# The first projections of causal attention, moved into the network ahead of it

### What is the reference?

```python
x = x + layernorm(local_attention(layernorm(x)))      # x: 4 x 1024 x 256, 16 heads
x = x + layernorm(gelu_network(layernorm(x)))         # 256 -> 1024 -> 256, weights composed from 32 primitives
x = x + layernorm(causal_attention(layernorm(x)))     # Wq, Wk, Wv, Wo: 256 x 256, ALiBi
x = x + layernorm(ternary_network(layernorm(x)))

def causal_attention(x):                              # per batch and head, head size 16
    q, k, v = x @ Wq.T, x @ Wk.T, x @ Wv.T
    scores = q @ k.T / sqrt(16) - slope * (j - i)
    return softmax(where(j <= i, scores, -inf)) @ v @ Wo.T
```

### Which lines change?

The four weights of causal attention are loaded at the begin of the network's block, turned at the end of step 0 and split. The network's pipeline takes two more units of tokens, 8 and 9, which are the 512-token groups 0 and 1, now as attention's input: they are normed and turned, but not projected up. In steps 8 and 9 eight products make batch 0's queries and keys of them, which are scaled, split and stored to scratch. Attention's block begins with the loads of the constants and of quad 0; its own first norm, transposes, projections and stores are gone. ScalarE now issues its part of quad 0's loads ahead of the constants' copies. The GELU ring and the network's output buffer move into `shared`.

```diff
+        EARLY = [(g, m, half) for g in range(2) for m in range(2) for half in range(KT)]
+        EARLY_BANKS = (2, 3, 2, 3, 2, 3, 4, 5)
...
+            @block.sync
+            def _(sp):
+                for m, name in enumerate(("Wq", "Wk", "Wv", "Wo")):
+                    sp.dma_start(c.raw[:, m], ins["L1_attn_" + name].rearrange("(a p) i -> p a i", p=P))\
+                      .then_inc(c.w_in, 16)
+                for i, (g, m, half) in enumerate(EARLY):
+                    for part, tile in enumerate((c.part_hi, c.part_lo)):
+                        sp.wait_ge((c.qk_hi, c.qk_lo)[part], i + 1)
+                        sp.dma_start(c.scratch[0, m, part, half * P:(half + 1) * P, g * G:(g + 1) * G],
+                                     tile[:, i % 4, :]).then_inc(c.stored[i % 4], 16)
...
+                def project_early(numbers):
+                    for i in numbers:
+                        g, m, half = EARLY[i]
+                        pe.wait_ge(n.xt_lo_done, KT * (U + g + 1))
+                        if i < 2:
+                            pe.wait_ge(s_gelu, FT * U)
+                        elif i < 6:
+                            pe.wait_ge(c.qk_lo, i - 1)
+                        else:
+                            pe.wait_ge(n.normed, GT * (U - 1))
+                        products(pe, banks[:, EARLY_BANKS[i], :], [pr for kt in range(KT) for pr in split3(
+                            (c.w_hi[:, m, kt, half * P:(half + 1) * P], c.w_lo[:, m, kt, half * P:(half + 1) * P]),
+                            (n.xt_hi[:, g, kt, :], n.xt_lo[:, g, kt, :]))]).then_inc(c.qk, 1)
...
                 def step(u, par):
                     if is_unit(u):
                         up(u, par)
+                    if is_step(u, U):
+                        project_early(range(0, 2))
+                    if is_step(u, 1):
+                        pe.wait_ge(c.w_lo_done, 4 * KT)
                     if is_unit(u - 1):
                         down(u - 1, 1 - par, (0, 1))
-                    if is_unit(u + 1):
+                    if takes_tokens(n, u + 1):
                         turn_tokens(pe, n, k, u + 1, 1 - par)
                     if is_unit(u - 1):
                         down(u - 1, 1 - par, (2, 3))
+                    if is_step(u, 0):
+                        turn_weights()
+                    if is_step(u, U):
+                        project_early(range(2, 4))
+                    if is_step(u, U + 1):
+                        project_early(range(4, 8))
...
-                    for n in range(8):
+                    for n in range(0 if is_first(b) else 8):
...
                 def project_qk(b):
                     if is_first(b):
+                        for s in s_stored:
+                            act.wait_ge(s, 64)
+                        load(act, b, 0, range(1, SLOTS))
                         split_weights()
-                        deviation(b)
...
+                        return
...
                     if is_first(b):
-                        for s in s_stored:
-                            act.wait_ge(s, 64)
-                        load(act, b, 0, range(1, SLOTS))
+                        act.wait_ge(s_const, 4)
```

More of the change, by code:

```diff
@@ L1273, in _, with turned_weights, split_weights_view, causal_front @@
                     each_pair(pool, w, lows)
-def ffn_gelu(nc, sem, k, ins):
+def turned_weights(banks, m, kt):
+    return banks[:, 4 + m, kt * E:(kt + 1) * E].rearrange("x (q p n) -> x q p n", q=QUADS, p=QPAIRS)
+def split_weights_view(t, m, kt):
+    if m < 2:
+        return t[:, m, kt, :].rearrange("x (q n p) -> x q p n", q=QUADS, p=QPAIRS)
+    return t[:, m, kt, :].rearrange("x (q p n) -> x q p n", q=QUADS, p=QPAIRS)
+def causal_front(nc, keep, sem, k):
+    def sb(name, shape, dt=F32, side="left"):
+        return keep.enter_context(nc.sbuf_tensor(name, shape, dt, side=side))
+    c = Names()
+    c.sb = sb
+    c.xt_hi, c.xt_lo = sb("e_xt_hi", [P, 2, KT, G], F32R), sb("e_xt_lo", [P, 2, KT, G], F32R)
+    c.scratch = nc.dram_tensor("d_scratch", [B, 2, 2, E, S], F32).ap()
+    c.w_in, c.w_turned, c.w_hi_done, c.w_lo_done = (sem("e_" + n) for n in ("w_in", "w_turned", "w_hi", "w_lo"))
+    c.qk, c.qk_hi, c.qk_lo = sem("e_qk"), sem("e_qk_hi"), sem("e_qk_lo")
+    c.stored = [sem(f"e_stored{n}") for n in range(4)]
+    return c
+def causal_weights(c, k):
+    c.w_hi = c.sb("e_w_hi", [P, 4, KT, E], F32R, "right")
+    c.w_lo = c.sb("e_w_lo", [P, 4, KT, E], F32R, "right")
+    c.part_hi = c.sb("e_part_hi", [P, 4, G], F32, "right")
+    c.raw = c.part_hi[:].rearrange("p m (a e) -> p m a e", a=KT)
+    c.part_lo = k.shared[:, 8 * G:12 * G].rearrange("p (r n) -> p r n", r=4)
+def ffn_gelu(nc, sem, k, ins, c):
     with ExitStack() as ctx:
@@ L1284, in ffn_gelu @@
         w2_hi, w2_lo = sb("b_w2_hi", [P, FT, E], F32R), sb("b_w2_lo", [P, FT, E], F32R)
-        n = ffn_buffers(sb, sem, "b_")
+        n = ffn_buffers(sb, sem, "b_", c, k.shared[:, 4 * G:8 * G].rearrange("p (g t e) -> p g t e", g=2, t=GT))
         compose_weights(nc, sem, k, ins, n, w1_hi[:], w1_lo[:], w2_hi[:], w2_lo[:])
+        causal_weights(c, k)
         RING = 4
-        act_ring = sb("b_act_ring", [P, RING, G])
+        act_ring = k.shared[:, 0:RING * G].rearrange("p (r n) -> p r n", r=RING)
         h_hi, h_lo = sb("b_h_hi", [P, 2, FT, G], F32R), sb("b_h_lo", [P, 2, FT, G], F32R)
@@ L1292, in ffn_gelu, with turn_weights @@
         U = GROUPS
+        EARLY = [(g, m, half) for g in range(2) for m in range(2) for half in range(KT)]
+        EARLY_BANKS = (2, 3, 2, 3, 2, 3, 4, 5)
+        SCALES = (float(D) ** -0.5, 1.0)
         with nc.Block() as block:
+            @block.sync
[8 more added lines that the diff above has]
+                                     tile[:, i % 4, :]).then_inc(c.stored[i % 4], 16)
             @block.tensor
             def _(pe):
+                def turn_weights():
+                    pe.wait_ge(c.w_in, 64)
+                    for m in range(4):
+                        for kt in range(KT):
+                            for a in range(KT):
+                                last = pe.transpose(banks[:, 4 + m, kt * E + a * P:kt * E + (a + 1) * P],
+                                                    c.raw[:, m, a, kt * P:(kt + 1) * P], ident[:])
+                        last.then_inc(c.w_turned, 1)
+                def project_early(numbers):
[11 more added lines that the diff above has]
+                            (n.xt_hi[:, g, kt, :], n.xt_lo[:, g, kt, :]))]).then_inc(c.qk, 1)
                 def up(u, par):
@@ L1335, in _, with early_high @@
             def _(act):
+                def early_high(numbers):
+                    for i in numbers:
+                        act.wait_ge(c.qk, i + 1)
+                        if i >= 4:
+                            act.wait_ge(c.stored[i % 4], 32)
+                        act.activation(c.part_hi[:, i % 4, :].bitcast(F32R), banks[:, EARLY_BANKS[i], :], ACT.Copy,
+                                       scale=SCALES[EARLY[i][1]]).then_inc(c.qk_hi, 1)
                 def step(u, par):
@@ L1343, in step @@
                                .then_inc(s_gelu, 1)
-                    if is_unit(u + 1):
+                    if is_step(u, U):
+                        early_high(range(0, 2))
+                    if takes_tokens(n, u + 1):
                         deviations(act, n, u + 1, 1 - par)
@@ L1347, in step @@
                         output_deviations(act, n, u - 2, par)
-                    if is_unit(u + 1):
+                    if takes_tokens(n, u + 1):
                         high_tokens(act, n, k, u + 1, 1 - par)
+                    if is_step(u, 0):
+                        for m in range(4):
+                            act.wait_ge(c.w_turned, m + 1)
+                            for kt in range(KT):
+                                act.activation(split_weights_view(c.w_hi, m, kt), turned_weights(banks, m, kt),
+                                               ACT.Copy).then_inc(c.w_hi_done, 1)
+                    if is_step(u, U):
+                        early_high(range(2, 4))
+                    if is_step(u, U + 1):
+                        early_high(range(4, 8))
                 high_tokens(act, n, k, 0, 0)
@@ L1355, in _, with early_low @@
             def _(dve):
+                def early_low(numbers):
+                    for i in numbers:
+                        dve.wait_ge(c.qk_hi, i + 1)
+                        dve.scalar_tensor_tensor(c.part_lo[:, i % 4, :].bitcast(F32R), banks[:, EARLY_BANKS[i], :],
+                                                 SCALES[EARLY[i][1]], c.part_hi[:, i % 4, :], ALU.mult, ALU.subtract)\
+                           .then_inc(c.qk_lo, 1)
                 def step(u, par):
@@ L1366, in step @@
                         moments_beside(dve, n, k, u, par, f, ys)
+                    if is_step(u, U):
+                        early_low(range(0, 2))
                     norms_after(dve, n, k, u, par, ys)
```

(84 more changed lines are left out.)

### What did one profiled run look like?

How to read it: one execution, slowest core, us unless ns; L and a number is a source line. 1 busy time by engine, 2 the same in 40 slices (tenths; PEclk the granted TensorE clock), 3 DMA queues, 4 the chain that set the end, 5 groups by cost and what they waited for, 6 DMA issues and landing times. The chain is left out here.

```text
span 1700.6 us, 25283 instructions
## 1 busy us (share of the span) xinstructions
PE 1367.4 (80%) x8729; PEld 945.9 (56%) x8729; DVE 1111.8 (65%) x2389; ACT 800.3 (47%) x1380; POOL 513.4 (30%) x571
## 2 busy tenths in 40 slices
PE   2887889649897999955788888888888887549997
PEld 1465555338785888944454455445545442337776
DVE  3679879743355576445878866886687760366786
ACT  3355553324453333220256655665566666355552
POOL 1331706315113455410112112121112221125664
PEclk7888968759997999965689999998999997678999
DMA  4000000209640000069234324432534100100001
GB/s 148 0 1 0 1 1 1 62 1 202 124 109 0 1 0 1 1 158 124 27 115 61 39 39 125 52 45 33 136 40 64 14 3 1 39 13 1 25 25 50
DMA packets 80659, 80.07 MB, mean 47 GB/s; under 512 B 51377, under 2 KB 66529, under 8 KB 77473
## 3 DMA queue, kind: packets, MB, share of 16 engines
q1 hardware_dynamic: 62560, 70.25, 20.4%
q10 hardware_dynamic: 16800, 7.67, 2.3%
q0 software_dynamic: 1184, 0.70, 0.7%
HBM read 56.43 MB, written 20.97 MB: 46 GB/s over the span
## 5 line engine op out<-in xcount | busy, mean ns | idle before, releaser
L1992 ACT ACTIVATE shared<-banks 128x512 f32<-128x512 f32 x576 | 313.2, 597 | 244.5 <-PE banks L1806 237.8
L2112 DVE TENSOR_REDUCE d_top<-banks 128x1 f32<-128x512 f32 (+3 forms) x512 | 275.3, 583 | 95.9 <-PE banks L1839 79.9
L2207 POOL TENSOR_SCALAR_AFFINE_SELECT shared<-shared 128x256 f32<-128x256 f32 (+1 forms) x320 | 115.4, 361 | 561.1 <-ACT shared L1992 553.6
L1806 PE MATMUL banks<-d_queries,d_keys 54*128 54x512 f32 (+3 forms) x768 | 153.5, 438 | 51.7 <-ACT shared L1992 44.8
L1825 PE MATMUL banks<-d_keys,d_queries 52*128 52x512 f32 (+3 forms) x768 | 153.6, 439 | 44.9 <-DMA d_queries<-d_scratch 13.6
L1855 PE MATMUL banks<-shared,d_value 128*17 128x512 f32 (+3 forms) x1536 | 170.7, 537 | 15.7 <-POOL shared L2207 13.3
L1806 PEld LDWEIGHTS banks<-d_queries,d_keys 54*128 54x128 f32 x768 | 69.2, 197 | 198.5 <-ACT shared L1992 155.1
L1825 PEld LDWEIGHTS banks<-d_keys,d_queries 52*128 52x128 f32 x768 | 74.0, 211 | 87.8 <-DVE d_top L2112 31.4
L2112 DVE TENSOR_REDUCE d_top_late<-banks 128x1 f32<-128x256 f32 (+3 forms) x256 | 112.1, 481 | 16.0 <-PE banks L1839 16.0
L1380 POOL TENSOR_TENSOR b_h_lo<-b_act_ring,b_h_hi 128x512 fp32r<-128x512 f32 x64 | 84.5, 1329 | 87.0 <-DVE b_h_hi L1363 87.0
L2540 POOL TENSOR_TENSOR shared<-shared 128x512 f32<-128x512 f32 x64 | 85.3, 1357 | 77.9 <-ACT shared L2419 77.7
(11 more groups left out here) (360 smaller groups left out, 3428.0 us busy)
## 6 DMA issues: line engine op xcount, KB each, us to landing
d_keys<-d_scratch SPq DMA_DIRECT2D x93, 128.0 KB, 6.7
d_queries<-d_scratch SPq DMA_DIRECT2D x93, 128.0 KB, 8.7
d_scratch<-d_part_hi SPq DMA_DIRECT2D x32, 256.0 KB, 2.1
d_scratch<-d_part_lo SPq DMA_DIRECT2D x32, 256.0 KB, 2.1
shared<-in_L_ffn_fc_B_dram SPq DMA_DIRECT2D x23, 256.0 KB, 3.7
c_raw_a<-in_L_ffn_fc_A_dram SPq DMA_DIRECT2D x20, 256.0 KB, 3.6
x<-in_L_attn_x_dram SPq DMA_DIRECT2D x4, 1024.0 KB, 8.4
out_dram<-x SPq DMA_DIRECT2D x8, 512.0 KB, 2.9
```

The source lines that it names most:

```text
L1806: last = pe.matmul(banks[:, S_BANK + (first + slot) % BANKS, off:off + G - at], keys[rows, quad, p, kt * P:(kt + 1) * P], queries[rows, qu ...
L1992: act.activation(prob[:, n % PROBS, h, :], banks[:, S_BANK + i % BANKS, :], ACT.Exp)\
L2112: dve.tensor_reduce(out, banks[:, MAX_BANK + (HEADS * n + h) % max_ring(unit), off * P:(off + width) * P], AX_X, ALU.max, negate=True)\
L2207: pool.affine_select(out=tri, in_=tri, pattern=pattern, compare_op=ALU.is_ge, fill=0.0, base=0, channel_multiplier=-1).then_inc(s_causal, 1)
```

### How fast was the old version?

| what | value |
|---|---|
| time, median of 3 runs | 1711.93 us (1709.03 to 1720.92) |
| profiled execution | 1702.31 us, span 1700.6 us |
| granted TensorE clock, mean | 0.876 of full speed |
| PE, DVE, ACT, POOL busy | 80%, 65%, 47%, 30% |
| last output statistics of the GELU network begin (L1440) | 720.78 us |
| last addition of the GELU network (L1505) | 724.95 us, 2.34 us long |
| transposes of attention's weights (L1726) | 735.3 to 738.5 us, 16 of them |
| GpSimd issues its first constant rows (L2184) | 738.64 us |
| first products of the values (L116 in `project_v`) | 762.44 us |
| first reduction of row maxima (L2112) | 783.14 us |

### Faster or slower?

Run time went up by 0.69%.

Over 20 runs each, the changed kernel took 1717.85 us in the median (1705.44 to 1730.82) and the kernel before 1706.83 us (1693.82 to 1720.92). The ratio is 1.0069, with a 95% interval of 1.005 to 1.0088. The profiled execution took 1714.27 us.

The account below looks back on a forecast made before the run. The seam before attention's row maxima was taken as the path: attention begins about 12 us later, yet maxima come 13 us earlier (20 unshared). Weighed against the other side's 1718 us, this gave a 9 us gain: 1703 us, range 1688 to 1716.

Parts of the forecast that it names:

- shared half and half that is 21 us, landing near 769 us: Attention's lead-in: constant rows split DMA engines evenly with quads 1 to 3's loads; maxima near 769 against 781.95 us, 13 us won.
- The 10.6 us that the rows were to take alone: Attention's lead-in: the constant rows' packets alone filled 13.3% of 80 us, counted as 10.6 us of all engines.
- the forecast 20 us: Attention's lead-in: the gain claimed if the constant rows did not share the DMA engines with the later loads.
- The other side: Constant rows' DMA: turns packet by packet, rows some 40 us, maxima near 788 us, kernel 1718 us; no separate chance given.
- The 4 KB read at about 0.5 us: Constant rows' DMA: each of GpSimd's 896 packets, 56 to an engine, waits for one such read.
- 746.5 us: Attention's lead-in: forecast issue time of the constant rows, after ScalarE's copies, about 5.5 us into attention.
- forecast to begin 12 us later: End of the network: some 15 us more of projections and transposes, partly offset, so attention begins at 741 us.
- the last output norm would run beside the projections: End of the network: last output norm and addition overlap the added projections, in return for some 15 us more work.
- The transposes of weights: Network, TensorE: sixteen at 0.2 us each, within 6.4 us for all transposes, about 2 us falling into an existing wait.
- The pacing by row maxima: Attention after its lead-in: VectorE's row maxima set the pace, claimed unchanged.

### Why was the prediction wrong?

**The outcome and its cause.** 1703 us was forecast, with a gain of 9 us; measured were 1717.85 us and a loss of 11.0 us. The network's tail, from its last unit's first GELU to attention's first instruction, grew by 9.3 us. Attention's lead-in, from there to the first reduction of row maxima, could have shrunk by 22 us (54.0 us before, 31.7 us without the collision), and did not: it took 55.8 us. GpSimd's constant rows, off the path before, became the last thing that TensorE waits for (46.6 us), because they now share the DMA engines with the reads of quads 1 to 3, the keys and queries of the later rounds of heads. With those reads held back until the rows had landed, the lead-in fell from 55.8 to 31.7 us and the kernel took 1691.24 us against 1700.77 us of the kernel before, run beside it (ratio 0.9903). So the collision turns a gain, 0.6% by these medians and 1.0% by the ratio, into a loss of 0.7%.

**The step that failed: "shared half and half that is 21 us, landing near 769 us".** The two queues did not share time half and half, they shared packets: 829 against 817 from 748 to 780 us, while SyncE's filled 86.3% of the engines' time and GpSimd's 19.2%. GpSimd's packets held 0.8 KB in the mean (0.63 MB in 817) and SyncE's 4.1 KB (3.40 MB in 829, about half of them 8 KB and the others tiny), so at nearly equal counts the reads had most of the engines' time. From the rows' first packet to their last it took 36.5 us, against 14.4 us in the kernel before and 15.1 us with the later reads held back.

Two smaller parts of the same term failed with it. The 10.6 us that the rows were to take alone came from the share of the engines that they filled; at the pace that the kernel before shows, 343 packets in 6 us, the 896 take some 16 us even when nothing shares with them. And 9.6 us between the rows' issue and their first packet, in which SyncE's and ScalarE's reads moved and the rows did not, stood in no term of the sum; turns packet by packet do not account for them, and why the rows stood still stays open. From the first row's issue to the first maxima it took 48.0 us in all. Nor were the forecast 20 us to be had without sharing: with the later reads held back, the 22.3 us of the lead-in less the tail's 9.3 us leave 13.0 us.

**The other side had the mechanism, and its numbers came out partly by luck.** It was named: turns packet by packet, some 40 us for the rows, maxima near 788 us, the kernel at 1718 us. For the turns the runs show nearly equal counts: 829 to 817 in the changed kernel, 177 to 177 with quad 1 alone beside the rows, 88 to 88 in the kernel before. The 4 KB read at about 0.5 us was an estimate; as the mean of such packets it is close, 4.1 KB and 0.54 us in the kernel before and 4.1 KB and 0.53 us in the changed one, but no single packet of those reads is one: half are 8 KB, the others tiny. The 896 packets took 36.5 us from the first to the last. The maxima began at 785.47 us. But the rows were issued 9 us sooner in the changed kernel's profile than forecast (737.50 against 746.5 us) and took 8 us longer, standstill included; and 1718 us meant a loss of 6 us on the time before as it was then known, 1711.93 us, where 11.0 us were measured against 1706.83 us. The kernel before already showed equal counts, 88 packets of ScalarE's reads to 88 of SyncE's from 770 to 776 us, which spoke for this side.

**The network's tail: right in direction, a little large, and for another reason.** Attention was forecast to begin 12 us later; in its own stretch it is 9.3 us. It is no accident of one execution: two with the old tail show 40.75 us, three with the new one 50.05 or 50.06 us. That the last output norm would run beside the projections was half true. VectorE takes the low parts of the third and fourth projection first (until 721.70 us) and only then the last unit's statistics, so two units' transposes and four projections stand ahead of the norm, the other four beside it. With each early projection cut from six products to one the stretch shrank by 4.1 us, which is those four. The transposes of weights, which the sum also counted, show no cost: from the network's first GELU to the last unit's first it was 166.0 us before and 165.6 us after.

**The pacing by row maxima behind it: unchanged, as forecast.** From the first reduction to the end of the first round of maxima it is 22.4 us in both kernels (783.14 to 805.57 us, 786.66 to 809.09 us). The later part of attention was 8.2 us longer in the changed kernel's profile, from the first exponential to the last group of them (632.1 against 623.9 us), but the kernel before with only its first reads reordered showed 634.3 us. So that is not put down to the change.

### What carries over to other kernels?

When work is taken off the front of a stage, list what is left on each DMA queue at that moment and count packets, not bytes: a queue of small packets moved about one packet for each of its neighbour's here (817 to 829), long ones included. What must land first is issued first, and the bulk reads of later rounds are held behind it; here one wait was worth 24.1 us of the lead-in. The rows' first packet still came 7.4 us after its issue, behind the first round's own reads, so issuing the rows ahead of those is the next thing to try; no run here did. Of the projections moved into the pipeline's last steps, the four beside its last output norm showed no cost here; the four ahead of it made up the 4.1 us by which the tail shrank when five of six products were left out of each.

### What did the runs show of the hardware that was not expected?

A queue with issued work stood still while others moved. In the changed kernel GpSimd's first packet came 9.6 us after its issue, about when ScalarE's reads ended; with the later reads held back it came after 7.4 us, and in the kernel before, where no reads were under way, after 1.2 us. Three queues with issued work were not seen to take turns, though pairs were; the cause is open.

Reordering DMA issues did little where the wait was for the reads that came first anyway: in the kernel before, with quads 1 to 3 held back until quad 0 had landed, quad 0's reads still kept TensorE waiting for 10.35 us of 13.6 us. And the later part of attention took 623.9 and 634.3 us, from the first to the last group of exponentials, in single executions of two kernels that differ only in the order of their first reads. That is about as much as the whole effect studied here; only stretches that begin and end at the change, and medians of many runs, could tell it.
